# Products of keys and values on GpSimd, with decay and receptance held in PSUM, in a fused attention and RWKV block

**Profiler page.** How to read it: one execution, slowest core, us unless ns; L and a number is a source line. 1 busy time by engine, 2 the same in 40 slices (tenths; PEclk the granted TensorE clock), 3 DMA queues, 4 the chain that set the end, 5 groups by cost and what they waited for, 6 DMA issues and landing times. The chain is left out here.

```text
span 162.0 us, 2359 instructions; the slowest of 8 cores (156.4 to 162.0 us)
## 1 busy us (share of the span) xinstructions
PE 146.4 (90%) x880; PEld 102.3 (63%) x880; DVE 117.2 (72%) x148; ACT 71.6 (44%) x175; POOL 33.1 (20%) x38
## 2 busy tenths in 40 slices
PE   7499899899999999999999679995899759999993
PEld 5246684589569857899579346375877105557752
DVE  0006536799099999979999998999999963426704
ACT  3013822201488613655989626617954103513410
POOL 0000601120002000700439960060960000010000
PEclk9969999987999999999999996999999969999999
DMA  5999999993000000000441000000000000000102
GB/s 110 237 274 304 342 349 320 336 336 154 4 0 2 0 4 0 0 0 21 105 104 33 0 0 0 0 4 0 0 4 0 0 0 0 4 0 4 59 6 65
DMA packets 6027, 12.89 MB, mean 80 GB/s; under 512 B 928, under 2 KB 3872, under 8 KB 4992
## 3 DMA queue, kind: packets, MB, share of 16 engines
q1 hardware_dynamic: 6016, 12.74, 25.9%
HBM read 11.16 MB, written 0.52 MB: 72 GB/s over the span
## 5 line engine op out<-in xcount | busy, mean ns | idle before, releaser
L766 DVE TENSOR_TENSOR_SCAN states<-decay,states 128x1032 f32<-128x1032 f32 (+1 forms) x17 | 36.1, 2163 | 0.4 <-ACT decay L986 0.3
L753 DVE TENSOR_TENSOR states<-vrep,k_sb 128x1024 f32<-128x1024 f32 (+1 forms) x11 | 18.6, 1692 | 4.2 <-ACT vrep L994 4.2
L776 DVE TENSOR_TENSOR states<-states,r_sb 128x2048 f32<-128x2048 f32 (+1 forms) x9 | 18.3, 2043 | 0.0
L1207 POOL COPY states<-carry 128x8 f32<-128x8 f32 x8 | 11.6, 1452 | 13.1 <-PE bank L454 13.0
L454 PE MATMUL bank<-states,heads 128*32 128x512 f32 x64 | 10.4, 660 | 4.0 <-DVE states L776 4.0
L1196 POOL TENSOR_TENSOR ln_rstd<-ln_var,half_neg 128x1 f32<-128x1 f32 x4 | 4.3, 1068 | 47.9 <-DVE ln_var L806 36.0
L1212 POOL COPY carry<-states 128x8 f32<-128x8 f32 x8 | 10.7, 1340 | 15.2 <-DVE states L766 15.2
L406 PE MATMUL bank<-xm,Wv 128*128 128x128 f32 x64 | 9.3, 314 | 0.3 <-issue 0.3
L406 PEld LDWEIGHTS bank<-xm,Wv 128*128 128x128 f32 x64 | 8.9, 227 | 0.6 <-issue 0.5
L986 ACT ACTIVATE decay<-inv_diag 128x512 f32<-128x512 f32 x16 | 9.1, 638 | 0.1
L1042 ACT ACTIVATE xm<-bank,consts 128x128 f32<-128x128 f32 x24 | 6.8, 381 | 5.3 <-PE bank L397 5.3
(11 more groups left out here) (156 smaller groups left out, 276.3 us busy)
## 6 DMA issues: line engine op xcount, KB each, us to landing
Wv<-in_Wv SPq DMA_DIRECT2D x1, 1024.0 KB, 10.8
Wk<-in_Wk SPq DMA_DIRECT2D x1, 1024.0 KB, 13.1
Wr<-in_Wr SPq DMA_DIRECT2D x1, 1024.0 KB, 15.3
Wg<-in_Wg SPq DMA_DIRECT2D x1, 1024.0 KB, 17.9
Wo<-in_Wo SPq DMA_DIRECT2D x1, 1024.0 KB, 20.2
Wfk<-in_Wfk SPq DMA_DIRECT2D x1, 1024.0 KB, 22.6
Wfr<-in_Wfr SPq DMA_DIRECT2D x1, 1024.0 KB, 25.7
Wfv<-in_Wfv SPq DMA_DIRECT2D x1, 1024.0 KB, 27.4
```

What stands on the lines that cost most here:

```text
L753: v.tensor_tensor(st, v_rows, k_row, ALU.mult).then_inc(kv_ready, n)
L766: v.tensor_tensor_scan(st[:, cols], w[:, cols], st[:, cols], 0.0, ALU.mult, ALU.add).then_inc(scanned, GP // pieces)
L776: v.tensor_tensor(st, st, r_row, ALU.mult).then_inc(prod_ready, n)
L1207: g_.tensor_copy(states[:, buf(h, c), :, 0], first).then_inc(row0_ready, 1)
```

**Timings so far.**

| what | value |
|---|---|
| median of 3 executions | 166.71 us (165.53 to 183.9) |
| the profiled execution's own time | 164.09 us |
| its span on the slowest core, core 6 | 162.0 us |
| spans of all cores | 156.4 to 162.0 us |
| TensorE busy | 146.4 us (90%) |
| VectorE busy | 117.2 us (72%) |
| ScalarE busy | 71.6 us (44%) |
| GpSimd busy | 33.1 us (20%) |

**Reference program.**

```python
xk, xw, xv, xr, xg = (xm[:, :, j] for j in range(5))
w = jnp.exp(-jnp.exp(time_decay + jnp.tanh(xw @ td_w1) @ td_w2)).reshape(b, l, h, s_)
r = (xr @ Wr.T).reshape(b, l, h, s_)
k = (xk @ Wk.T).reshape(b, l, h, s_)
v = (xv @ Wv.T).reshape(b, l, h, s_)
...
def step(s, rkvw):
    r_t, k_t, v_t, w_t = rkvw
    a = k_t[..., :, None] * v_t[..., None, :]
    out = jnp.einsum('bhi,bhij->bhj', r_t, u * a + s)
    s = a + w_t[..., :, None] * s
    return (s, out)
...
xk2 = xc + sx2 * ffn_maa_k
xr2 = xc + sx2 * ffn_maa_r
rr = jax.nn.sigmoid(xr2 @ Wfr.T)
kk = jnp.square(jax.nn.relu(xk2 @ Wfk.T))
return x1 + rr * (kk @ Wfv.T)
```

**Modification.** GpSimd computes the products of k and v of 14 of the 16 chunks (the first two stay on VectorE), and the addition that ends a mix for the second half and for the gate. The decay of one slot lies in a PSUM bank of four rows, of which there are two in turn, and each scan is cut into two of four rows. The product with r reads the PSUM bank of the projection, so r is not copied. Chunks are 128 columns wide, with the column before the half in the first place; the last step of the first half is done by a small operation for each chunk (`wkv_carry`), and there are eight buffers. The input of the second half's low-rank mix and the input of the feed-forward keys of the first half are formed by ScalarE (scale) and GpSimd (add), where TensorE had products with scaled copies of the weights. The order of the work changes: on TensorE the second half's v and k come ahead of the first half's gate. The core of the diff:

```diff
+NO_DECAY = 200.0
+DVE_KV = 2
+SROWS = 4
 PAIR = 2
 GP = 2
 CROWS = GP * SL
 NCH = SL * G // GP
-NS = 6
+NS = 8
...
-        reduce_bank, head_bank, wo_bank, xcT_bank, fill_bank = bank[3], bank[4], bank[5], bank[6], bank[7]
-        w1_bank = reduce_bank
+        reduce_bank, head_bank, wo_bank, xcT_bank, fill_bank = bank[3], bank[4], bank[7], bank[6], bank[7]
+        decay_bank = (bank[1], bank[5])
         mean_of, var_of = head_bank[:, T:2 * T], xcT_bank[:, 0:T]
-        fr_bank, fv_bank = (bank[2], xcT_bank), (bank[7], bank[2])
-        fk_bank = (bank[0], bank[1], bank[3], bank[4])
-        shift_bank = bank[2]
+        fr_bank, fv_bank = (bank[0], xcT_bank), (bank[5], bank[1])
+        fk_bank = (bank[2], bank[7], bank[3], bank[4])
+        shift_bank = wo_bank
...
+        def kv_operands(h, c):
+            s, gp = divmod(c, G // GP)
+            now = slice(h * T, (h + 1) * T - 1)
+            v_rows = vrep[:, gp * GP:(gp + 1) * GP, :, now].rearrange("p g s t -> p (g s) t")
+            k_row = k_sb[:, s, now].unsqueeze(1).to_broadcast([P, CROWS, T - 1])
+            return states[:, buf(h, c), :, 1:T], v_rows, k_row
...
             def front_w1(h):
                 pe.wait_ge(w_mix, W_MIX)
-                wide = claim(h, "w1")
-                parts = ((wide[:, 0:T], 0, P), (w1_bank[DD:DD + DM, 0:T], P, NMIX * DM))
-                pe.wait_ge(w1x_ready, SL)
-                for s in range(SL):
-                    pe.wait_ge(xa_ready, NH * SL)
-                    for ps, lo, hi in parts:
-                        mm(ps, maa_w1[:, s, lo:hi], xa[:, s, h * T + 1:(h + 1) * T + 1], start=(s == 0), stop=False)
-                    pe.wait_ge(sx_ready, h * SL + s + 1)
-                    for ps, lo, hi in parts:
-                        last = mm(ps, maa_w1x[s][:, lo:hi], sx[:, s, toks(h)], start=False, stop=(s == SL - 1))
+                ps = claim(h, "w1")
+                pe.wait_ge(xx1_ready, 1)
+                for s in range(SL):
+                    mm(ps[:, 0:T], maa_w1[:, s, 0:P], xx1[:, s, :], start=(s == 0), stop=(s == SL - 1))
+                for s in range(SL):
+                    last = mm(ps[DD:DD + DM, T:2 * T], maa_w1[:, s, P:NMIX * DM], xx1[:, s, :], start=(s == 0), stop=(s == SL - 1))
                 last.then_inc(front_filled, 1)
...
                 pe.wait_ge(w_landed["Wfk"], 16)
                 ps = slots(claim(0, "fk"))
-                pe.wait_ge(xc_ready, 1 + SL)
+                pe.wait_ge(xk2_ready, SL)
                 for o in outs:
-                    for w, x in ((w_proj["Wfk"], xc[:, :, 1:HROW]), (wfk_x, sx2[:, :, toks(0)])):
-                        if o == 0 and w is wfk_x:
-                            pe.wait_ge(sx2_ready, SL)
-                            pe.wait_ge(sx2_first_ready, 1)
-                            pe.wait_ge(wfk_x_ready, SL)
-                        for s in range(SL):
-                            last = mm(ps[:, o, :], w[:, s, o, :], x[:, s, :], start=(w is not wfk_x and s == 0), stop=(w is wfk_x and s == SL - 1))
+                    for s in range(SL):
+                        last = mm(ps[:, o, :], w_proj["Wfk"][:, s, o, :], xk2[:, s, toks(0)], start=(s == 0), stop=(s == SL - 1))
                 if outs[-1] == SL - 1:
                     last.then_inc(front_filled, 1)
...
-            def wkv_kv(h, c, n=1):
+            def wkv_kv(h, c):
                 s, gp = divmod(c, G // GP)
-                if c == 0:
-                    dve.wait_ge(k_ready, 1 if h == 0 else KEYS_READY[h])
-                if h == 0 and s == 1:
-                    dve.wait_ge(k_ready, KEYS_READY[h])
-                if c < G // GP:
-                    if h == 0:
-                        dve.wait_ge(spread_ready, GP * (gp + n))
-                    else:
-                        for landed in vrep_landed[gp:gp + n]:
-                            dve.wait_ge(landed, 16 * GP * G)
-                freed = h * NCH + c + n - 1 - NS
-                if freed >= 0:
-                    dve.wait_ge(reduced, freed // (G // GP) + 1)
-                    if freed < NCH:
-                        dve.wait_ge(carried, freed + 1)
-                v_rows = vrep[:, gp * GP:(gp + n) * GP, :, toks(h)].rearrange("p g s t -> p (g s) t")
-                k_row = k_sb[:, s, toks(h)].unsqueeze(1).to_broadcast([P, n * CROWS, T])
-                st = states[:, buf(h, c):buf(h, c) + n, :, 1:HROW].rearrange("p b r t -> p (b r) t")
-                v.tensor_tensor(st, v_rows, k_row, ALU.mult).then_inc(kv_ready, n)
+                dve.wait_ge(k_ready, 1)
+                dve.wait_ge(spread_ready, GP * (gp + 1))
+                v.tensor_tensor(*kv_operands(h, c), ALU.mult).then_inc(kv_ready, 1)
             def wkv_scan(h, c):
-                s = c // (G // GP)
-                dve.wait_ge(kv_ready, h * NCH + c + 1)
+                n = h * SL + c // (G // GP)
                 dve.wait_ge(row0_ready, h * NCH + c + 1)
-                w, st = decay[:, s, :, :].rearrange("p a t -> p (a t)"), states[:, buf(h, c), :, :].rearrange("p a t -> p (a t)")
-                pieces = GP if h == 0 and c == 0 else 1
-                for g in range(pieces):
-                    dve.wait_ge(decay_ready, (h * SL + s) * GP + (g + 1) * GP // pieces)
-                    cols = slice(g * CROWS * HROW // pieces, (g + 1) * CROWS * HROW // pieces)
-                    v.tensor_tensor_scan(st[:, cols], w[:, cols], st[:, cols], 0.0, ALU.mult, ALU.add).then_inc(scanned, GP // pieces)
+                if h * NCH + c < DVE_KV:
+                    dve.wait_ge(kv_ready, c + 1)
+                else:
+                    dve.wait_ge(pool_kv_ready, h * NCH + c + 1 - DVE_KV)
+                dve.wait_ge(decay_ready, n + 1)
+                for lo in range(0, CROWS, SROWS):
+                    st = states[:, buf(h, c), lo:lo + SROWS, :].rearrange("p a t -> p (a t)")
+                    v.tensor_tensor_scan(st, decay_bank[n % 2][:, :], st, 0.0, ALU.mult, ALU.add).then_inc(scanned, 1)
+            def wkv_carry(c):
+                s, gp = divmod(c, G // GP)
+                dve.wait_ge(scanned, GP * (c + 1))
+                dve.wait_ge(last_decay_ready, 1)
+                dve.wait_ge(last_kv_ready, 1)
+                v.scalar_tensor_tensor(carry[:, c, :], states[:, buf(0, c), :, T - 1], last_decay[:, s:s + 1],
+                                       last_kv[:, s, gp * CROWS:(gp + 1) * CROWS], ALU.mult, ALU.add).then_inc(carried, 1)
             def wkv_prod(h, c, n=1):
                 s = c // (G // GP)
                 if c == 0:
-                    dve.wait_ge(r_ready, h + 1)
+                    dve.wait_ge(ru_ready, (h + 1) * SL)
                 dve.wait_ge(scanned, GP * (h * NCH + c + n))
-                r_row = r_sb[:, s, toks(h)].unsqueeze(1).to_broadcast([P, n * CROWS, T])
-                st = states[:, buf(h, c):buf(h, c) + n, :, 0:T].rearrange("p b r t -> p (b r) t")
+                if h == 0:
+                    dve.wait_ge(carried, c + n)
+                r_row = slots(front_bank(h, "r"))[:, s, :].unsqueeze(1).to_broadcast([P, n * CROWS, T])
+                st = states[:, buf(h, c):buf(h, c) + n, :, :].rearrange("p b r t -> p (b r) t")
                 v.tensor_tensor(st, st, r_row, ALU.mult).then_inc(prod_ready, n)
...
+            wkv_carry(2)
+            wkv_carry(3)
             wkv_prod(0, 2, 2)
             mix(1, MIX_K)
-            wkv_bonus_v(0)
+            wkv_scan(0, 4)
             mix(1, MIX_W)
-            wkv_scan(0, 4)
             wkv_scan(0, 5)
-            wkv_kv(0, 6, 2)
             mix(1, MIX_R)
+            wkv_bonus(0)
+            wkv_carry(4)
+            wkv_carry(5)
             wkv_prod(0, 4, 2)
             wkv_scan(0, 6)
+            mix(0, MIX_G)
+            wkv_bonus_v(0)
             wkv_scan(0, 7)
-            wkv_kv(1, 0)
+            wkv_carry(6)
+            wkv_carry(7)
             wkv_prod(0, 6, 2)
-            wkv_kv(1, 1)
             wkv_scan(1, 0)
             wkv_scan(1, 1)
             back_centre(0)
-            wkv_kv(1, 2)
             back_weight(0)
+            wkv_prod(1, 0, 2)
             wkv_bonus(1)
+            mix(1, MIX_G)
...
             def td_decay(h, s):
-                act.wait_ge(rate_ready, h * SL + s + 1)
-                if h > 0:
-                    act.wait_ge(scanned, (s + 1) * (G // GP) * GP)
-                for g in range(GP):
-                    a(decay[:, s, g * SL:(g + 1) * SL, 1:HROW], rate[:, s, :].unsqueeze(1).to_broadcast([P, SL, T]), ACT.Exp, scale=-1.0).then_inc(decay_ready, 1)
+                n = h * SL + s
+                act.wait_ge(rate_ready, n + 1)
+                if n == 1:
+                    act.wait_ge(mixed[MIX_R], 1)
+                if n >= 2:
+                    act.wait_ge(scanned, (n - 1) * (G // GP) * GP)
+                a(slots(decay_bank[n % 2]), rate[:, h, s, 0:T].unsqueeze(1).to_broadcast([P, SROWS, T]), ACT.Exp, scale=-1.0).then_inc(decay_ready, 1)
+            def td_last():
```

(128 more changed lines are left out.)

135 lines of the change are left out of this document (52 added, 83 removed), and 6 rows, old and new, of the table FRONT_BANKS.

**Estimate beforehand.** Both VectorE and TensorE were taken to bound the recurrence; with TensorE at about 72 us plus some idle time, 87.7 us would become 77, a gain of 11 us. Forecast: 156 us, 149 to 164 in 8 cases of 10.

**Effect.** The kernel now needs 4.3% more time.

The changed kernel takes 173.22 us (median of 4 runs, 171.69 to 178.96); the kernel before took 166.12 us on the same chip (4 runs, 164.4 to 183.9). The ratio is 1.043, with a 95% interval of 1.0248 to 1.0613: slower, by some 7 us, where 10 us less were forecast.

What follows compares the result with a forecast made beforehand.

Steps and rivals of the forecast that it cites:

- the gain that did not come: In the recurrence: 77 us forecast for the 87.7 us of before, a gain of 11 us.
- TensorE sets the new pace, not VectorE: In the recurrence: VectorE's 85.7 us fall to about 66 us, TensorE's 80.3 to about 72, so TensorE bounds it.
- the idle time in the sum: In the recurrence: about 72 us of TensorE's work, with some idle time kept by the first half's chain, make 77 us.
- The carries: Eight small operations on VectorE in the recurrence, forecast to give back perhaps 1.5 us of its savings.
- The block between GpSimd and VectorE: GpSimd standing still while VectorE multiplies two SBUF operands: expected to go for long operations and stay for the mixes.
- GpSimd's price: A product of 1016 elements on GpSimd bounded by 3.2 us, 45 us for 14, which fits in the recurrence.
- The way to the other side: Block stays or turns round; 14 products cost 1.1 us more each, 15 us against 11, near 171 us; slower by over 2%: 7%.

**Why the prediction was wrong.**

**Main cause.** TensorE, whose list is in order, stands still for 15.2 us of the recurrence instead of 7.3 (from VectorE's first product of k and v to TensorE's last sum over state rows; medians of six of the eight cores), and its granted clock often falls behind a wait to the lower of its two levels (1.2 of 2.4 GHz; 0.50 in the trace). The largest single wait is 3.5 to 4.7 us: the first half's gate projection waits for an addition that the change gave to GpSimd, and that addition stands in GpSimd's list behind a product of the second half which itself waits for v's rows. With that addition alone put one place ahead, the gate's wait went on every core, and the recurrence fell from 94.0 to 89.7 us, where the kernel before has 89.4; the kernel took 170.38 us, beside 169.53 of the kernel before, run alongside. This is shown. The trace also shows what the product waits for: on one core the last transfer of its rows of v is issued at 80.54 us and lands at 82.59, and the product starts at 82.72. This explains the loss against the kernel before, not the gain that did not come.

**"TensorE sets the new pace, not VectorE": half right.** TensorE's work fell as forecast or further: the products with the scaled keys' weights 4.3 us, the low-rank input 6.6 to 2.2, the hidden layer 1.0, together 9.7 us. But VectorE, forecast to fall from 85.7 to 66 us, fell to 77.5, and not where it was needed. In the first half of the recurrence products, additions and a shift worth 11.5 us left its list on the best core, while eight carries brought 8.7 us, blocked mixes 1.2, more idle time 1.5 and longer scans 0.5. Its last product with r of that half ended 46.4 us after the start (44.3 to 47.4 on the six cores), 45.7 before, and TensorE's last sum of the half needs it. That sum ended 1.2 us later in the kernel before; so even without TensorE's waits the first half would have taken some 45.5 to 48.6 us (an estimate, from these figures), where it took 46.9 before. With the gate's addition and the first carries both put ahead, that product ended at 44.5 and 44.8 us on two cores, and the half 1.2 us later. With six of GpSimd's products given back to VectorE on top of better orders it ended at 50.0 us, and the half 1.2 to 1.7 us later on all eight cores: there VectorE set the pace.

**The failed step: the idle time in the sum.** I took 72 us of TensorE's work and 5 us of idle for a recurrence of 77 us. The best core measured 76.2 and 14.5, 90.7 in all: 9.5 us more idle, 4.2 us more busy. The idle on that core is the gate's 3.5 us, the feed-forward keys' 3.5 (their input and their PSUM bank come later than before, and ScalarE's read of the second half's gate is the last to end), two waits for the first sums over state rows of a half 3.1, ScalarE's square 2.0, the low-rank input's addition 1.2, and small gaps. I had listed what the change gives GpSimd as work that fits in the stage, 45 us, and not asked, for each piece, what stands ahead of it in GpSimd's list and who on TensorE waits behind it; and I had taken it for granted that VectorE would no longer hold TensorE up.

**The clock was left out of the sum.** On the best core it made above all three groups of products longer, each behind a wait or in its wake: v's projection took 5.37 us for 3.84, 16 products of the mixes 3.09 for 1.71, the feed-forward's keys 6.40 for 3.81. That is 5.5 us, and two smaller groups add 1.4; without them TensorE's work would have been some 69 us, even less than the 72 forecast. On four of the six cores the gate's projection too took 5.4 to 6.3 us in place of 3.81; their recurrences take 93.6 to 95.8 us against 90.7 and 90.8 where it kept the clock. The Trainium skill ("TensorE: Matmul & The Clock Gate", "What's actually happening") says that the throttled level is the default and activity releases it; the trace agrees (0.50 behind a wait of 2.7 us, 1.00 in the same stretch before). The lower clock follows from the waits, but it has a price of its own. In the kernel with four waits taken away by order, two cores with a mean clock of 0.94 in the recurrence took 85.5 and 86.8 us and six with 0.89 to 0.90 took 88.7 to 90.4 us, though TensorE stood idle longer on the two (13.3 and 13.7 us against 11.3 to 13.0). With two waits filled by products that nobody reads, one core came to 0.96 and 88.3 us, with the first half still 50.9 us long; another, at 0.91, took 93.0. The kernel's time gave nothing (179.9 us, at the lowest 170.91), so what a held clock is worth to it stays open.

**The carries: a size wrong by six.** I took 1.5 us for eight carries (the small operations of VectorE that pass the state from one half to the next); they took 8.7 us, 1133 ns for eight elements, and 0.34 us for two where GpSimd ran nothing beside them. The block between GpSimd and VectorE, which I expected to go for the long operations and stay for the mixes, did just that (scans and products with r, with one PSUM operand, 2.33 and 2.29 us beside GpSimd; mixes 883 ns for 684), and it hit these as well, in the reverse direction. The Trainium skill ("SBUF — State Buffer", "SBUF: two separate sides") says that the port pair of VectorE and GpSimd goes to whichever starts first, for a whole instruction; the trace agrees: two carries took 3.69 us and ended with GpSimd's products. For TensorE's waits it counts only in part: with the first two carries put ahead (0.34 us) TensorE's wait of 2.7 us went, came back as 3.1 us one step later, and the recurrence stayed at 93.8 us. VectorE's work fell to 77.5 us, not 66, also for the mixes and a weight that took 1.79 us for 0.68. By the trace that miss kept the first half from getting shorter; no run took the block away from all carries, so how much of the forecast gain it alone cost is not shown.

**GpSimd's price: right.** A bound of 3.2 us was put on a product; it took 2.34 us, and 14 took 32.7. The way to the other side that I named, mixes and scans waiting for GpSimd's products at 1.1 us each and an end near 171 us, has nearly the right end, but that is luck. The block did turn round, on the carries and the mixes (some 8 us of VectorE in all) and not on the scans; and the loss against the kernel before came from the gate's wait.

**What stays open.** Of the 11 us of gain forecast in the recurrence, the best kernel seen on all eight cores gave 1.2 (88.2 against 89.4): the one with the four waits taken away and six products back on VectorE, whose lowest time, 164.94 us, is level with the 165.46 of the kernel before. TensorE's idle time there is still 13.0 us, spread over waits of which each, once taken away, left another behind it; which order, or which lighter list on VectorE, frees them together was not found.

**What to carry to other kernels.**

Before work goes to a slower helper engine, write out that engine's list, and for each entry name who waits for it and whether the entry ahead of it can itself wait for something late (a transfer, another half's data): an idle engine is no free one if its list is in order. When the engine that sets the pace loses work but not its waits, the sum is work plus waits, and a wait can be paid again in the clock of the products behind it. Work taken from an engine helps a stage only if the engine's list up to that stage's last product gets shorter: here 11.5 us went and as much came back. A tiny operation on VectorE with SBUF operands beside long ones on GpSimd was priced by GpSimd's instruction (1133 ns on average), not by its own length (0.34 us for two).

**What the hardware showed unexpectedly.**

- An operation of eight elements on VectorE took up to 2.37 us, ending with a GpSimd product of 2.33, while a scan of 512 elements per partition with one PSUM operand ran beside the same products unhindered (2.33 us for two, 2.34 with none beside them).
- TensorE's granted clock fell to 0.50 behind a wait of 2.7 us for the first sum over rows, and the gate's projection kept the upper level behind waits of 3.50 and 3.74 us (3.81 us) but took 5.4 to 6.3 us behind waits of 3.76 to 4.73: one execution, one place, and from core to core 0 or up to 2.5 us more.
- Products issued only to keep the clock held it for v's projection on one core (3.81 us) and not on another (5.38), with the same waits filled.
- Sixteen transfers of 64 KB took SyncE 10.78 us to issue, 0.67 us each, while one lands 2.1 us after its issue (the last is issued at 80.54 us and lands at 82.59): the issuing sets when the last rows are there.
